# Mamba block and Hadamard FFN on eight cores: the out-projection as three fp32r products, with its preparation spread over the scan's chunks

## The edit

- The out-projection uses three fp32r products per tile in place of one plain fp32 matmul. `w_hi` and `w_lo` for it take over slots of the in-projection's weights, the parts of `yg` those of `xt_hi` and `xt_lo`.
- ScalarE scales the eight tiles of `w_out` four and four in the first two chunks (three, three, two before) and copies their high parts in the following chunks, ahead of the exponentials. GpSimd subtracts the low parts around its C.B products of the chunks 2 and 3.
- The first half's first four tiles move from ahead of the last diagonal products to behind them. Its `yg` parts are one ScalarE copy and one VectorE subtraction of 128x1024; those of the second half are two and two of 128x512 at the start of `out_phase`.
- ScalarE's silu of the own conv channels comes ahead of the silu of the first six tiles of `z`.

```diff
+def out_products(nc, dst, w_hi, w_lo, yg_hi, yg_lo, half, t):
+    wo_hi, wo_lo = (w[:, out_slot(t)].rearrange("p k m -> p (k m)") for w in (w_hi, w_lo))
+    hi, lo = yg_hi[:, half, t, :], yg_lo[:, half, t, :]
+    nc.tensor.matmul(dst[:], hi, wo_hi, start=(t == 0), stop=False)
+    nc.tensor.matmul(dst[:], hi, wo_lo, start=False, stop=False)
+    return nc.tensor.matmul(dst[:], lo, wo_hi, start=False, stop=(t == TI - 1))
...
-        O_SHARE = [3, 3, 2, 0]
+        O_SHARE = [TI // 2, TI // 2, 0, 0]
...
+            LOW_AHEAD, LOW_BEHIND = [(), (), (0, 1), (4, 5)], [(), (), (2, 3), (6, 7)]
             for j in range(NCH):
                 if j + 1 < NCH:
                     decay_state(j)
+                for t in LOW_AHEAD[j]:
+                    low_out(t)
                 last_times_cb(j)
+                for t in LOW_BEHIND[j]:
+                    low_out(t)
...
+            silu(b, C_C, SPLIT + 2)
+            silu(b, SPLIT + 3, NR - 1)
+            copy_z(Z_AMONG)
             act.wait_ge(z_copied, Z_AMONG)
             nc.scalar.activation(z[:, 0:Z_AMONG, :], z[:, 0:Z_AMONG, :], ACT.Silu).then_inc(z_gated, 1)
-            copy_z(Z_AMONG)
-            silu(b, C_C, SPLIT + 2)
-            silu(b, SPLIT + 3, NR - 1)
...
                     copy_small(j + 1)
+                    if j:
+                        for t in range((j - 1) * HALF, j * HALF):
+                            high_out(t)
...
             act.wait_ge(y_fin, NCH // 2)
+            nc.scalar.activation(yg_hi[:, 0], y[:, :, 0:P], ACT.Copy).then_inc(first_squared, 1)
...
+                if j == NCH - 1:
+                    dve.wait_ge(first_squared, 1)
+                    nc.vector.tensor_tensor(yg_lo[:, 0], y[:, :, 0:P], r32(yg_hi[:, 0]), ALU.subtract).then_inc(yg_lo_done, 1)
...
-                    pe.wait_ge(o_scaled, t + 1)
+                    pe.wait_ge(o_lo, t + 1)
                     if t == 0:
-                        pe.wait_ge(y_fin, NCH // 2)
+                        pe.wait_ge(yg_lo_done, 1)
                         pe.wait_ge(state_done, NCH - 1)
-                    nc.tensor.matmul(first_half[:], y[:, t, 0:P], o_raw[:, t, :], start=(t == 0), stop=(t == TI - 1))
+                    out_products(nc, first_half, w_hi, w_lo, yg_hi, yg_lo, 0, t)
...
-                else:
-                    first_out()
                 to_channels(j)
...
+            first_out()
             first_sums()
...
-                ins = nc.tensor.matmul(o_ps[0][:], y[:, t, 0:P], spare[:, t, :], start=(t == 0), stop=(t == TI - 1))
+                ins = out_products(nc, o_ps[0], w_hi, w_lo, yg_hi, yg_lo, 0, t)
...
-                ins = nc.tensor.matmul(o_ps[1][:], y[:, t, P:2 * P], spare[:, t, :], start=(t == 0), stop=(t == TI - 1))
+                pe.wait_ge(yg_lo_done, t // HALF + 1)
+                ins = out_products(nc, o_ps[1], w_hi, w_lo, yg_hi, yg_lo, 1, t)
```

More of the change, by code:

```diff
@@ L170, in own_slot, with out_slot, gated_parts @@
     return [W_DT, W_C, W_B][n] if n < 3 else W_X + n - 3
+def out_slot(t):
+    return NM - TI + t
+def gated_parts(xt_hi, xt_lo):
+    return [t[1][:].rearrange("p k c -> p (k c)").rearrange("p (h t c) -> p h t c", h=OT, t=TI) for t in (xt_hi, xt_lo)]
+def out_products(nc, dst, w_hi, w_lo, yg_hi, yg_lo, half, t):
[4 more added lines that the diff above has]
+    return nc.tensor.matmul(dst[:], lo, wo_hi, start=False, stop=(t == TI - 1))
 def scan_phase(nc, a, ident, x1, y, z, spare, w_hi, w_lo, xt_hi, xt_lo, fv, had32, tile_had, fv_in, csd, csg, rotd,
@@ L251, in scan_phase @@
         own_x = late_mem[:, 0:2, :].rearrange("p t d -> p (t d)").rearrange("p (k c) -> p k c", k=KD)
+        yg_hi, yg_lo = gated_parts(xt_hi, xt_lo)
         first_sq = xdt_mem[0].rearrange("p (t c) -> p t c", t=TI)
@@ L311, in scan_phase @@
         z_done, z_copied, z_gated = sem("z_done"), sem("z_copied"), sem("z_gated")
-        o_scaled, first_squared = sem("o_scaled"), sem("first_squared")
+        o_scaled_hi, o_lo, first_squared = sem("o_scaled_then_hi"), sem("o_lo"), sem("first_hi_then_squared")
+        yg_lo_done = sem("first_gated_lo")
         skip_ready = sem("skip_ready")
@@ L349, in chunks, with o_scaled_count, o_hi_count @@
             return ap.rearrange("p (j t) -> p j t", t=Q)
-        O_SHARE = [3, 3, 2, 0]
+        O_SHARE = [TI // 2, TI // 2, 0, 0]
         assert sum(O_SHARE) == TI and O_SHARE[-1] == 0
+        def o_scaled_count(t):
+            return t + 1 + t // HALF * HALF
+        def o_hi_count(t):
+            return o_scaled_count(t) + HALF
         def flat(w):
@@ L596, in decay_state, with low_out @@
                                         ALU.mult).then_inc(o_decayed, 1)
+            def low_out(t):
+                pool.wait_ge(o_scaled_hi, o_hi_count(t))
+                nc.gpsimd.tensor_tensor(flat(w_lo[:, out_slot(t)]), o_raw[:, t, :], flat(r32(w_hi[:, out_slot(t)])), ALU.subtract)\
+                    .then_inc(o_lo, 1)
+            LOW_AHEAD, LOW_BEHIND = [(), (), (0, 1), (4, 5)], [(), (), (2, 3), (6, 7)]
             for j in range(NCH):
@@ L770, in _, with high_out @@
             o_split = 0
+            def high_out(t):
+                act.wait_ge(o_scaled_hi, o_scaled_count(t))
+                act.wait_ge(proj_ps, PI0[NBK + 1])
+                nc.scalar.activation(flat(w_hi[:, out_slot(t)]), o_raw[:, t, :], ACT.Copy).then_inc(o_scaled_hi, 1)
             for j in range(NCH):
@@ L783, in _ @@
                     act.wait_ge(fv_in, 16)
-                    nc.scalar.activation(o_raw[:, t, :], o_raw[:, t, :], ACT.Copy, scale=nw[:, t:t + 1]).then_inc(o_scaled, 1)
+                    nc.scalar.activation(o_raw[:, t, :], o_raw[:, t, :], ACT.Copy, scale=nw[:, t:t + 1]).then_inc(o_scaled_hi, 1)
                 o_split += O_SHARE[j]
             act.wait_ge(y_fin, NCH // 2)
+            nc.scalar.activation(yg_hi[:, 0], y[:, :, 0:P], ACT.Copy).then_inc(first_squared, 1)
             act.wait_ge(yd_done, GRP * (NCH - 1))
@@ L1316, in first_out @@
                 for t in range(FIRST_OUT):
-                    pe.wait_ge(o_scaled, t + 1)
+                    pe.wait_ge(o_lo, t + 1)
                     if t == 0:
-                        pe.wait_ge(y_fin, NCH // 2)
+                        pe.wait_ge(yg_lo_done, 1)
                         pe.wait_ge(state_done, NCH - 1)
-                    nc.tensor.matmul(first_half[:], y[:, t, 0:P], o_raw[:, t, :], start=(t == 0), stop=(t == TI - 1))
+                    out_products(nc, first_half, w_hi, w_lo, yg_hi, yg_lo, 0, t)
             def first_sums():
-                pe.wait_ge(first_squared, 1)
+                pe.wait_ge(first_squared, 2)
                 for t in range(TI):
@@ L1407, in out_phase @@
         ones_set, squared = sem("ones_set"), sem("squared")
+        yg_hi, yg_lo = gated_parts(xt_hi, xt_lo)
+        yg_hi_done, yg_lo_done = sem("gated_hi"), sem("gated_lo")
         out_done, norm_ps, ms_done, g_rs_done, x1_done = sem("out_done"), sem("norm_ps"), sem("ms_done"), sem("g_rs_done"), sem("x1_done")
@@ L1509, in high_down @@
             def high_down(n):
+                if n == 0:
+                    act.wait_ge(out_done, OT)
                 act.wait_ge(dn_in[n % DN_RAW], 16 * (n // DN_RAW + 1))
@@ L1525, in take_late @@
                 nc.scalar.activation(late[n], dn_ps[n % 2][:], ACT.Copy).then_inc(late_done, 1)
+            for h in range(2):
+                tiles = slice(h * HALF, (h + 1) * HALF)
+                nc.scalar.activation(yg_hi[:, 1, tiles, :], y[:, tiles, P:2 * P], ACT.Copy).then_inc(yg_hi_done, 1)
             for h in range(2):
@@ L1582, in low_weights @@
                 nc.vector.tensor_tensor(wgu_lo[:, r, 0], gu_raw[:, e % GU_RAW, 0], r32(wgu_hi[:, r, 0]), ALU.subtract).then_inc(g_lo, 1)
+            for h in range(2):
+                tiles = slice(h * HALF, (h + 1) * HALF)
+                dve.wait_ge(yg_hi_done, h + 1)
+                nc.vector.tensor_tensor(yg_lo[:, 1, tiles, :], y[:, tiles, P:2 * P], r32(yg_hi[:, 1, tiles, :]), ALU.subtract)\
+                    .then_inc(yg_lo_done, 1)
             nc.vector.tensor_copy(had[:], had32[:]).then_inc(consts_set, 1)
```

## The computation

```python
# u: (1, 2048, 512) float32; d_inner 1024, d_state 128, 64 heads of 16
z, xBC, dt = split(layernorm(u) @ in_proj_w.T)       # own projection
x, B, C = split(silu(causal_conv4(xBC) + conv_b))    # "own silu" below
dt = softplus(dt + dt_bias)
y = scan(x, dt, -exp(A_log), B, C) + x * D           # linear state-space scan
yg = y * silu(z)
yn = yg * rsqrt(mean(yg * yg) + eps) * norm_weight
u1 = u + yn @ out_proj_w.T                           # the out-projection
f = fwht(layernorm(u1) * SU_ug) / 64
h = silu(f @ W_gate.T * s_gate) * (f @ W_up.T * s_up)
out = u1 + (fwht(h * SU_dp) / 64) @ W_down.T * (Wscale_dp * 64)
```

## Baseline

| what | value |
|---|---|
| median of three timed runs | 359.43 us (359.42 to 361.33) |
| the profiled execution's own time | 359.48 us |
| span of its slowest core (core 2; all 351.3 to 357.7) | 357.7 us |
| TensorE busy, core 2 | 327.5 us (92%) |
| VectorE, ScalarE, GpSimd busy | 247.7, 188.6, 123.3 us |
| mean granted TensorE clock, cores 0 to 7 | 0.993, 0.990, 0.982, 0.982, 0.992, 0.983, 0.983, 1.000 |
| the scan's first chunk begins, core 2 | 214.51 us |
| first work of the next phase | 251.80 us |

### One profiled run, no edit

The page is one execution under the profiler, slowest core; times in us unless marked ns, Lnnn a source line. Parts: engine busy times, 40 slices in busy tenths (PEclk is TensorE's granted clock), DMA queues, the critical chain, the costliest instruction groups (busy, mean ns, idle before and its releaser), DMA issues. The chain is left out here.

```text
span 357.7 us, 5983 instructions; the slowest of 8 cores (351.3 to 357.7 us)
## 1 busy us (share of the span) xinstructions
PE 327.5 (92%) x2148; PEld 255.0 (71%) x2148; DVE 247.7 (69%) x447; ACT 188.6 (53%) x354; POOL 123.3 (34%) x175
## 2 busy tenths in 40 slices
PE   0788889899999999999999988999998989999994
PEld 0787567686777867777888865554456889999992
DVE  2889968999879977699599536885336364444424
ACT  2486176339643387435652387644154566666631
POOL 3594335104231122312320603421123185555531
PEclk9999899999999999999899999999899999999998
DMA  7997011000500057000530007140873475554101
GB/s 178 289 320 240 24 18 15 0 0 2 177 2 0 0 143 211 0 3 0 67 53 0 21 12 243 37 150 2 238 234 147 153 251 186 176 178 118 60 30 59
DMA packets 21157, 36.11 MB, mean 101 GB/s; under 512 B 4488, under 2 KB 6280, under 8 KB 20616
## 3 DMA queue, kind: packets, MB, share of 16 engines
q1 hardware_dynamic: 19016, 34.42, 31.1%
q0 software_dynamic: 2112, 1.31, 2.9%
HBM read 32.12 MB, written 4.92 MB: 104 GB/s over the span
## 5 line engine op out<-in xcount | busy, mean ns | idle before, releaser
L1092 PE MATMUL first_sum<-xt_hi,w_hi 128*128 128x512 f32 (+2 forms) x116 | 43.6, 376 | 0.5 <-DVE dt_work L855 0.5
L829 DVE SCALAR_TENSOR_TENSOR even_blocks<-raw,scan_vectors,even_blocks 128x256 f32<-128x256 f32 (+1 forms) x84 | 42.4, 570 | 1.7 <-ACT even_blocks L635 1.6
L1092 PE MATMUL first_half<-xt_hi,w_hi 128*128 128x512 f32 (+3 forms) x92 | 37.8, 411 | 5.9 <-DVE xt_lo L814 3.3
L1093 PE MATMUL first_sum<-xt_lo,w_hi 128*128 128x512 f32 (+2 forms) x116 | 39.4, 340 | 0.0
L1094 PE MATMUL first_sum<-xt_hi,w_lo 128*128 128x512 f32 (+2 forms) x116 | 39.4, 340 | 0.0
L829 DVE SCALAR_TENSOR_TENSOR odd_blocks<-raw,scan_vectors,odd_blocks 128x512 f32<-128x512 f32 x54 | 37.6, 760 | 0.1
L499 POOL COPY raw<-halo 128x3 f32<-128x3 f32 x45 | 16.8, 378 | 58.4 <-DVE even_blocks L829 37.3
L1093 PE MATMUL first_half<-xt_lo,w_hi 128*128 128x512 f32 (+3 forms) x92 | 34.3, 372 | 0.0
L1094 PE MATMUL first_half<-xt_hi,w_lo 128*128 128x512 f32 (+3 forms) x92 | 34.2, 371 | 0.0
L505 POOL COPY halo<-raw 128x3 f32<-128x3 f32 x36 | 13.2, 368 | 58.2 <-ACT odd_blocks L635 35.1
L634 ACT ACTIVATE raw<-first_sum 128x512 f32<-128x512 f32 (+1 forms) x28 | 14.0, 499 | 36.4 <-PE first_sum L1094 35.1
(11 more groups left out here) (262 smaller groups left out, 875.9 us busy)
## 6 DMA issues: line engine op xcount, KB each, us to landing
gu_w_raw<-in_w_gate SPq DMA_DIRECT2D x16, 256.0 KB, 4.0
gu_w_raw<-in_w_up SPq DMA_DIRECT2D x16, 256.0 KB, 4.8
dn_w_raw<-rotated_dram SPq DMA_DIRECT2D x16, 256.0 KB, 2.7
u_tiles<-in_u SPq DMA_DIRECT2D x3, 1024.0 KB, 9.8
odd_blocks<-in_w_in SPq DMA_DIRECT2D x10, 256.0 KB, 10.4
odd_blocks<-in_w_out SPq DMA_DIRECT2D x2, 1024.0 KB, 7.8
u_tiles<-in_u SPq DMA_DIRECT2D x2, 512.0 KB, 5.5
z<-in_w_down SPq DMA_DIRECT2D x1, 1024.0 KB, 13.2
```

Of the source, the lines that this page charges most:

```text
L829: ins = nc.vector.scalar_tensor_tensor(acc, raw_at(b, ci)[:, k:k + size], cw[:, t, k:k + 1], acc, ALU.mult, ALU.add)
L1092: nc.tensor.matmul(dst, w_hi[:, n, k, 0:m], hi[:, k], start=(k == 0), stop=False)
L1093: nc.tensor.matmul(dst, w_hi[:, n, k, 0:m], lo[:, k], start=False, stop=False)
```

## Measured

About level: a run takes 0.36% less time than it did.

The changed kernel takes 358.23 us (median of 13 runs) against 359.43 us before; the ratio is 0.9964 with a 95% interval of 0.9948 to 0.9981, so it is faster by about 1.3 us, 0.7 to 1.9 us. The prediction was 355.3 us, outside its own range (353.3 to 357.8 us) by 0.4 us; that is faster by 0.36%, within the 0.5% to which it gave a chance of 0.09. The profiled execution took 357.91 us, its slowest core 356.1 us.

What follows compares the result with a forecast made beforehand. The prediction took TensorE's order to bound the kernel at the scan's start and behind the boundary. Gains of 1.1 + 2.4 - 0.2 = 3.3 us, plus 0.8 us for the clock, gave 355.3 us, range 353.3 to 357.8 us.

Steps and rivals of the forecast that it cites:

- GpSimd's subtractions fit its gaps, 0.2 us for slips: In the scan, preparing w_out's parts was called tight but hidden, with GpSimd's 1.3 us subtractions in its gaps; 0.2 us taken off.
- The way to lose that was named: In the scan, late copies and subtractions delay decays and C.B products in two chunks by over 2 us each: 361.5 us.
- The clock: Behind the phase boundary, dense products give the lower-clock stretch an even chance to vanish, worth up to 1.8 us, counted 0.8.
- The scan's start: At the scan's first chunk, own silu first lets TensorE start when the z products end: about 1.1 us gained.
- The out-projection behind the boundary: Behind the phase boundary, twelve tiles of three fp32r products take 0.69 us each, not 0.89: 2.4 us saved.
- The last chunk: In the scan's last chunk, first products shrink from 3.70 to 2.8 us but wait for yg's low part: counted 0.

## Afterwards

### Why the prediction was wrong

- **Main cause: GpSimd's subtractions were not hidden.** The prediction said that GpSimd's eight subtractions of 1.3 us fit its idle gaps, and took off 0.2 us for slips. They do fit GpSimd's gaps; but they run beside VectorE operations whose two operands both lie in SBUF, and these took longer by up to the time that GpSimd still needed. `y` times `z` of the second chunk took 1.55 in place of 0.69 us, the 128x1024 subtraction in the last chunk 2.30 in place of 1.22 us, and TensorE stood waiting 0.99 and 0.59 us for what came out of them. The way from the scan's first product to the phase boundary grew from 37.3 to 39.3 us. With the subtractions cut to one column each and all else of the change in place it was 37.5 to 37.65 us, and the kernel took 356.02 us, 0.9896 of the time before, where the whole change gives 0.9964. The step that failed is the term "GpSimd's subtractions fit its gaps, 0.2 us for slips": they cost about 1.7 us of direct wait, and an estimated 1.3 us more through the clock.

  The traces tell the VectorE operations apart by where their operands lie: `y` times `z`, both operands in SBUF, took 1.55 us beside a pair of subtractions, 0.69 us without; operations with one operand in PSUM took 0.68 us beside the pairs of chunk 2 as without them, and L387, three in 1.87 us, 0.62 us each with GpSimd at work and without. GpSimd's pair stretched from 2.52 to 3.50 us where VectorE's subtraction came between.

- **The way to lose that was named did not happen.** The prediction feared that ScalarE's copies and GpSimd's subtractions would come too late and hold up the exponentials and GpSimd's own product of decays and C.B. In the third chunk these began 19.25 and 21.55 us behind the scan's first product, before the change 19.24 and 21.54 us; in the last chunk both came 0.9 us later, which is the wait that VectorE's late result had put before TensorE. The subtractions were in time for GpSimd and still in VectorE's way.

- **The clock: the right stretch, the wrong outcome.** The prediction gave an even chance that the stretch at half clock behind the phase boundary vanishes, worth 0.8 us, as dense products now stand among the small ones. It did not vanish: 6 of 8 cores show it in the profile after, 4 of 8 before, and the mean granted clock over all runs and cores is 0.9895 after and 0.9903 before (0.9896 in a second set of executions of the same kernel), which is no difference. One fall costs 1.6 us (10.29 or 11.9 us to the second residual). The fall hangs on how the work ahead is laid out: with GpSimd's subtractions cut away it was on 0 of 8 cores (mean clock 0.9932); with them and the one-column products put ahead of the first half's dense ones, again on 0 of 8 (0.9920); with the subtractions cut away and the own silu put back behind the z silu, next to the boundary on 8 of 8 (0.9891). So the scan's new waits cost twice, as time and through the clock: 0.9895 against 0.9932 is worth an estimated 1.3 us. In the profiles of these two, the cores with a mean clock of 0.999 or 1.000 show no fall ahead of 348 us, and those with 0.995 one. Counted by core and execution, a mean clock of 0.996 or more stands in 0 of 104 cases for the changed kernel and in 8 of 32 without the subtractions. By which rule each arrangement falls stays open.

- **The scan's start: right.** 1.1 us was forecast for running the own silu ahead of the z silu, 1.19 us was measured. That order alone, in the kernel before, brought 2.5 us (356.52 us, 0.9930), 1.19 us as the gap and an estimated 0.8 us through the clock (mean 0.9927, 0.9903 before; a fall behind the boundary on 1 of 8 cores); what is left lies within the interval of 1.6 to 3.4 us.

- **The out-projection behind the boundary: right, slightly large.** Twelve tiles at 0.2 us were to save 2.4 us. The way from the boundary to the second residual went from 12.40 to 10.29 us at full clock, so 2.11 us. The size was off because the 3.56 us of four fp32 tiles held a tail: the starts of two fp32 tiles lay 0.86 us apart (the four at 257.20, which hold no tail, took 3.43 us), not 0.89, and 12 x (0.86 - 0.69) is 2.0 us.

- **The last chunk: nearly right.** Moving the first products behind the diagonal ones was counted as 0. Without the subtractions the whole scan is 0.2 to 0.35 us longer than before: TensorE now stands idle for 1.03 us ahead of the last chunk's transposes, until VectorE has made its weighted rows, which the first products filled before, but the products behind are shorter.

- **Not in the prediction: 0.7 us given back in the FFN.** The first reload of the rotated w_down came later, counted from the second residual. On core 2 it took 3.95 us from issue, 3.46 us before (chain of waits of the changed kernel):

```profile
278.31 2.00 DMA rotated_dram<-z
280.32 3.95 DMA dn_w_raw<-rotated_dram
```

  On the mean of the eight cores ScalarE's first high part of it stands 20.23 us behind the second residual, 19.50 before, and the FFN behind keeps the distance. It is near 20.2 us also with the subtractions cut away, and 19.68 us with the silu order alone. Why was not tried.

The direct terms sum to -1.19 + 2.0 - 2.11 + 0.7 = -0.6 us; the clock's mean (0.9903 to 0.9895) adds an estimated 0.3 us, and the mean span of all cores over the runs fell by 0.4 us (355.02 to 354.66), that of the slowest core by 0.8 us (357.33 to 356.50). With GpSimd's part cut away the direct terms are -1.19 + 0.25 - 2.11 + 0.7 = -2.35 us, the clock's mean (0.9903 to 0.9932) is worth an estimated -1.0 us, and the mean span fell by 3.36 us.

### What to carry to other kernels

An idle engine is not a free engine: before work goes to GpSimd, list the VectorE operations beside it that read two operands from SBUF (1.55 in place of 0.69 us here), and put the GpSimd work beside those that read PSUM (0.68 us with it and without), or behind them. Where a stretch is bound by TensorE, read the granted clock of all cores, before and after, and over several executions, as one profile's count of falls scatters: a wait of 1.1 to 1.2 us some 37 us ahead of a dense stretch moved the kernel by about twice its length here (2.5 us with the silu order alone; 2.8 us of mean span with GpSimd's subtractions cut to one column). When small products have to be placed near a boundary, try them on the other side of the dense ones (0.5 us of wait filled, and falls on 0 of 8 cores in place of 6, mean clock 0.9920 in place of 0.9895).

### What the runs showed of the hardware that was not expected

- VectorE, with two operands in SBUF, and GpSimd did not share evenly here: the operation that started later took longer, and ended behind the end of the other's instruction by a little less than its own time alone (0.55 of 0.69 us, 1.08 of 1.22 us, 1.15 of 1.26 us). `y` times `z` started 1.0 us ahead of the end of GpSimd's pair and took 0.86 us more than its 0.69. Wherever it overlapped a pair, with durations of 0.83, 1.06, 1.55 and (with the last pair moved behind VectorE's low part) 1.76 us, it ended 0.55 us behind the pair's end. The other way round, GpSimd's second subtraction of the last pair, started at 245.68 in the middle of VectorE's low part, took 2.27 in place of 1.26 us and ended 1.15 us behind it. With one column each that pair took 1.31 to 1.32 us beside VectorE's 1.22, and 0.36 us or less elsewhere.
- The fall of TensorE's granted clock from 1.00 to 0.50 next to the phase boundary went from 0 of 8 cores to 8 of 8 (six behind the boundary, two some 7 us ahead of it) when the old order of two silus put a gap of 1.12 us some 37 us ahead of it; over all executions the mean granted clock went from 0.9932 to 0.9891. In this pair of runs the one with more idle time has more falls; with 0.65 us of wait taken out of the last chunk the profile has 8 of 8 falls in place of 6, so idle time alone does not order the runs. Which chain leads from the gap to the fall is open.
- A count of falls in one profile can mislead. With 0.65 us of wait taken out of the last chunk it went from 6 to 8 of 8 cores, yet the mean granted clock over all executions did not drop (0.9895 to 0.9899), and the mean span of all cores fell by the 0.6 us. With the one-column products moved as well the profile has a fall at the boundary on no core, while the mean clock rose to 0.9909 only; the ratio was 0.9919.
